# Moving two normalisations to ScalarE, the gates to another pair, and re-ordering the head of an attention and experts kernel

**Profile.** The page is one execution under the profiler, slowest core; times in us unless marked ns, Lnnn a source line. Parts: engine busy times, 40 slices in busy tenths (PEclk is TensorE's granted clock), DMA queues, the critical chain, the costliest instruction groups (busy, mean ns, idle before and its releaser), DMA issues. The chain is left out here.

```text
span 1811.2 us, 49104 instructions
## 1 busy us (share of the span) xinstructions
PE 1590.7 (88%) x18603; PEld 1117.1 (62%) x18604; DVE 1007.6 (56%) x2573; ACT 358.0 (20%) x771; POOL 853.5 (47%) x984
## 2 busy tenths in 40 slices
PE   3999999898989999998989899999981989888886
PEld 2676676676766667766666666666660555555454
DVE  4666565565656566656656565656564333333387
ACT  1121111111111112111111111111110444444211
POOL 4444444544444445444445444544452444444455
PEclk9999999998989899999999899999995999999998
DMA  4000000000000000000000000000002222222343
GB/s 169 2 20 11 23 11 23 14 20 14 19 14 19 14 21 30 11 23 11 23 14 20 14 19 16 22 27 11 23 12 85 56 65 63 62 65 62 97 160 137
DMA packets 58002, 68.72 MB, mean 38 GB/s; under 512 B 10177, under 2 KB 42307, under 8 KB 57569
## 3 DMA queue, kind: packets, MB, share of 16 engines
q1 hardware_dynamic: 49344, 48.79, 8.9%
q0 software_dynamic: 8480, 17.13, 2.9%
HBM read 37.74 MB, written 28.66 MB: 37 GB/s over the span
## 5 line engine op out<-in xcount | busy, mean ns | idle before, releaser
L450 POOL TENSOR_TENSOR qd<-q_sb,q_decay 128x512 f32<-128x512 f32 (+3 forms) x516 | 428.9, 861 | 493.6 <-ACT q_sb L398 480.2
L398 ACT ACTIVATE q_sb<-ps_qg,bq_sb 128x512 f32<-128x512 f32 x129 | 88.6, 687 | 833.9 <-PE ps_qg L239 833.9
L996 POOL DMA_INDIRECT y_dram<-ye,xs x136 | 133.6, 982 | 178.8 <-DVE ye L985 159.6
L248 PEld LDWEIGHTS ps_kv<-wv_sb,xnT 128*128 128x128 f32 x1032 | 128.0, 195 | 138.0 <-DVE kd L575 137.4
L747 DVE TENSOR_TENSOR att<-ps_a,mask 128x512 int32<-128x512 int32 x256 | 164.6, 684 | 55.3 <-PE ps_a L265 53.7
L248 PE MATMUL ps_kv<-wv_sb,xnT 128*128 128x128 f32 x1032 | 148.8, 288 | 47.1 <-DVE kd L575 47.1
L758 DVE SCALAR_TENSOR_TENSOR state<-state,pw,ps_s 64x256 f32<-64x256 f32 x256 | 122.5, 478 | 109.3 <-PE ps_s L283 107.4
L502 POOL DMA_INDIRECT xs_dram<-erows,slot x128 | 125.7, 982 | 120.6 <-DVE erows L678 82.6
L587 DVE TENSOR_TENSOR v_sb<-ps_kv,bv_sb 128x512 f32<-128x512 f32 x129 | 89.2, 691 | 165.6 <-PE ps_kv L248 165.6
L239 PE MATMUL ps_qg<-xnT,wq_sb 128*128 128x512 f32 x258 | 154.9, 684 | 2.3 <-issue 2.3
L265 PE MATMUL ps_a<-qd,kd 64*32 64x32 f32 (+3 forms) x8192 | 151.0, 247 | 5.6 <-issue 5.6
(11 more groups left out here) (173 smaller groups left out, 2182.6 us busy)
## 6 DMA issues: line engine op xcount, KB each, us to landing
xs<-xs_dram SPq DMA_DIRECT2D x144, 66.0 KB, 1.8
state<-y_dram SPq DMA_DIRECT2D x16, 512.0 KB, 3.7
x_in<-x SPq DMA_DIRECT2D x17, 256.0 KB, 2.7
x_res<-x SPq DMA_DIRECT2D x16, 256.0 KB, 2.8
x_dram<-erows SPq DMA_DIRECT2D x16, 256.0 KB, 2.6
kbar<-x_dram SPq DMA_DIRECT2D x16, 256.0 KB, 3.9
out<-v_sb SPq DMA_DIRECT2D x16, 256.0 KB, 2.0
xs_dram<-pad SPq DMA_DIRECT2D x39, 66.0 KB, 1.9
```

The costliest lines, as they stand in the source:

```text
L248: last = pe.matmul(ps_kv[:, b, :], xnT[:, b, :], wv_sb[:, p, :], start=True, stop=True)
L450: last = pool.tensor_tensor(qd[a][:, u], q_sb[:, u, :, BL * a:P], decay, ALU.mult)
L996: pool.indirect_dma_start(out=y_dram, out_offset=bass.IndirectOffsetOnAxis(xs[:, v, P:P + 1].bitcast(U32), 0), in_=ye[:, v, :], in_offset= ...
```

**Old kernel.**

| | before |
|---|---|
| median of 3 runs | 1805.13 us (1804.28 to 1807.75) |
| profiled execution, its own time | 1813.35 us |
| its span in the trace | 1811.2 us |
| busy: PE, DVE, POOL, ACT | 88%, 56%, 47%, 20% of the span |
| mean granted clock of TensorE | 0.945 of full speed |
| V matmuls (L248), idle time of TensorE before them, by kd on VectorE | 47.1 us in all |

**Task.**

```python
def _layernorm(x, eps=1e-05):
    m = jnp.mean(x, -1, keepdims=True); v = jnp.var(x, -1, keepdims=True)
    return (x - m) / jnp.sqrt(v + eps)

def attention(x):
    xn = layer_norm(x) * gamma + beta
    Q, K, V = xn @ WQ.T + bQ, xn @ WK.T + bK, xn @ WV.T + bV     # in heads of 64
    gate, alpha = silu(xn @ Wg.T + bg), sigmoid(alpha_logit)
    for t in time:                                               # for each head
        h = alpha[:, None] * h + k[t][:, None] * v[t][None, :]
        o[t] = q[t] @ h
    return x + (o * gate) @ WO.T + bO

def experts(x):
    w, idx = top_k(softmax(x @ rw + rb), 2); w = w / sum(w)
    shared = (silu(x @ sw1) * (x @ sw2)) @ sw3
    routed = sum(w[e] * ((silu(x @ ew1[e]) * (x @ ew2[e])) @ ew3[e]) for e in idx)
    return shared + routed

x = _layernorm(x + attention(x))
x = _layernorm(x + experts(x))
```

**Patch.** Both normalisations of the attention phase go from VectorE (subtract, multiply) to ScalarE (an activation with scale and bias per token); GpSimd computes the bias as minus mean times root. The gates of the chosen experts are computed in pair 5, after kd, and not at the end of pair 4. In the head the constants are loaded through two queues with several semaphores in place of one, the activation table is loaded early, the first root goes ahead of alpha on GpSimd, and the tables are built in fewer steps.

```diff
         def _(sp):
             sp.dma_start(flat(x_in), x[0]).then_inc(x_loaded, 16)
-            for dst, src in loads:
-                sp.dma_start(flat(dst), src).then_inc(consts, 16)
+            sp.dma_start(flat(logit), alpha_logit).then_inc(logit_loaded, 16)
+            for dst, src in small:
+                sp.dma_start(flat(dst), src).then_inc(small_loaded, 16)
...
         def _(act):
+            def normalise(dst, src, shift, root, tells):
+                for b in range(NB):
+                    last = act.activation(dst[:, b, :], src[:, b, :], ACT.Identity, bias=shift[:, b:b + 1], scale=root[:, b:b + 1])
+                last.then_inc(tells, 1)
+
+            def x_normalise(i):
+                act.wait_ge(x_rstd, i + 1)
+                act.wait_ge(xT_ready, i)
+                normalise(xhat, x_in, xbias, rstd, xhat_done)
+
+            def z_normalise(i):
+                act.wait_ge(z_rstd, i + 1)
+                act.wait_ge(x1_saved, 16 * i + 16)
+                act.wait_ge(scattered, 16 * NB * TOPK * i + 16)
+                normalise(x1, z, zbias, rstd1, x1_done)
...
-            act.wait_ge(consts, ALL_CONSTS)
+            act.dma_start(flat(wq_sb), wq).then_inc(qk_loaded, 16)
+            act.dma_start(flat(wk_sb), wk).then_inc(qk_loaded, 16)
+            for dst, src in loads:
+                act.dma_start(flat(dst), src).then_inc(consts, 16)
+            act.wait_ge(pool_const, 3)
+            act.activation(warm[:], mhalf[:], ACT.Silu)
+            x_normalise(0)
+            act.wait_ge(small_loaded, 16 * len(small))
             x_copy(0)
...
                     projections(n + 1, (p + 1) % NP, 1 - u)
+                    if p == 1 and not first:
+                        z_normalise(g - 1)
+                    if p == 5:
+                        x_normalise(g + 1)
...
                 pool.tensor_tensor(shifted[:], stats[:, :, 1], eps[:], ALU.add).then_inc(step, 1)
-                pool.wait_ge(step, i + 1)
-                pool.tensor_tensor(result[:], shifted[:], mhalf[:], ALU.pow).then_inc(tells, 1)
+                pool.tensor_tensor(negative[:], zero4[:], stats[:, :, 0], ALU.subtract).then_inc(step, 1)
+                pool.wait_ge(step, 3 * i + 2)
+                pool.tensor_tensor(result[:], shifted[:], mhalf[:], ALU.pow).then_inc(step, 1)
+                pool.wait_ge(step, 3 * i + 3)
+                pool.tensor_tensor(shift[:], negative[:], result[:], ALU.mult).then_inc(tells, 1)
...
+            reciprocal_root(x_shifted, x_stats, 0, mv, ve, rstd, xneg, xbias, x_rstd)
             pool.wait_ge(tables, 1)
-            pool.tensor_tensor(alpha[:], euler[:], logit[:], ALU.pow).then_inc(pool_tables, 1)
-            reciprocal_root(x_shifted, x_stats, 0, mv, ve, rstd, x_rstd)
+            pool.tensor_tensor(alpha[:], euler[:], negated[:], ALU.pow).then_inc(pool_tables, 1)
...
-            dve.wait_ge(consts, ALL_CONSTS)
-            dve.tensor_scalar(logit[:], logit[:], -1.0, None, ALU.mult).then_inc(tables, 1)
             x_statistics(0)
             dve.wait_ge(x_parts, 1)
             aggregate(bst, mv, x_stats)
+            dve.wait_ge(logit_loaded, 16)
+            dve.tensor_scalar(negated[:], logit[:], -1.0, None, ALU.mult).then_inc(tables, 1)
...
-                if 2 * m <= BL:
-                    then(dve.tensor_tensor(k_decay[:, :, BL - 2 * m:BL - m], k_decay[:, :, BL - m:BL], by, ALU.mult))
+            for i in range(5, 7):
+                m = 1 << i
+                by = pw[:, i, 0].unsqueeze(2).to_broadcast([P, NP, m])
+                then(dve.tensor_tensor(q_decay[:, :, m:2 * m], q_decay[:, :, 0:m], by, ALU.mult))
+                if i == 5:
+                    then(dve.tensor_copy(k_decay[:], q_decay[:, :, BL:0:-1]))
             dve.nop().then_inc(tables_done, 1)
-            x_normalise(0)
...
                 dve.tensor_tensor(hots[:], hot[:, :, 0, :], hot[:, :, 1, :], ALU.add).then_inc(hots_done, 1)
 
+            def gates(i):
                 dve.wait_ge(w2_done, i + 1)
                 dve.tensor_scalar(den[:], w2u[:], 1.0, None, ALU.add).then_inc(den_done, 1)
...
-                    if p == 5:
-                        x_normalise(g + 1)
                     if p < NP - 1:
                         k_decayed(n + 1, p + 1, 1 - u)
+                        if p == RANKS and not first:
+                            gates(g - 1)
                         v_biased(n + 1, p + 1, 1 - u)
...
-                        if p == 1 and not first:
-                            z_normalise(g - 1)
```

More of the change, by code:

```diff
@@ L85, in attention_and_experts @@
         mhalf = sb("mhalf", [P, NB])
+        warm = sb("warm", [P, NB])
         eps = sb("eps", [P, NB])
@@ L89, in attention_and_experts @@
         alpha = sb("alpha", [P, NP])
-        pw = sb("pw", [P, 10, NP])
+        negated = sb("negated", [P, NP])
+        zero4, xneg, xbias, zneg, zbias = (sb(n, [P, NB]) for n in ("zero4", "xneg", "xbias", "zneg", "zbias"))
+        pw = sb("pw", [P, 10, 2, NP])
         k_decay = sb("k_decay", [P, NP, BL])
@@ L142, in attention_and_experts @@
         consts, x_loaded, xres_loaded = sem("consts"), sem("x_loaded"), sem("xres_loaded")
+        logit_loaded, small_loaded, qk_loaded = sem("logit_loaded"), sem("small_loaded"), sem("qk_loaded")
         tables, pool_tables, dve_step = sem("tables"), sem("pool_tables"), sem("dve_step")
@@ L166, in attention_and_experts @@
         x_parts, z_parts = sem("x_parts"), sem("z_parts")
-        loads = [(wq_sb, wq), (wk_sb, wk), (wv_sb, wv), (wg_sb, wg), (wo_sb, wo), (bq_sb, bq), (bk_sb, bk), (bg_sb, bg),
-                 (gamma_sb, gamma), (beta_sb, beta), (logit, alpha_logit), (rw_sb, rw),
-                 ]
+        small = [(gamma_sb, gamma), (beta_sb, beta), (bq_sb, bq), (bk_sb, bk), (bg_sb, bg)]
+        loads = [(wg_sb, wg), (wv_sb, wv), (wo_sb, wo), (rw_sb, rw)]
         experts = [(s1_sb, s1), (s2_sb, s2), (s3_sb, s3), (up_sb, e_up), (down_sb, e_down)]
@@ L306, in _ @@
             x_transposes(0)
-            pe.wait_ge(consts, ALL_CONSTS)
+            pe.wait_ge(qk_loaded, 32)
             pe.wait_ge(xnT_done, 1)
             project_q(0, 0)
+            pe.wait_ge(consts, ALL_CONSTS)
             project_kgv(0, 0)
@@ L431, in _ @@
                 group(g)
+            z_normalise(G - 1)
             keep_x1T(G - 1)
@@ L436, in _, with reciprocal_root @@
         def _(pool):
-            def reciprocal_root(step, stats_ready, i, stats, shifted, result, tells):
+            def reciprocal_root(step, stats_ready, i, stats, shifted, result, negative, shift, tells):
                 pool.wait_ge(stats_ready, i + 1)
                 pool.tensor_tensor(shifted[:], stats[:, :, 1], eps[:], ALU.add).then_inc(step, 1)
-                pool.wait_ge(step, i + 1)
-                pool.tensor_tensor(result[:], shifted[:], mhalf[:], ALU.pow).then_inc(tells, 1)
+                pool.tensor_tensor(negative[:], zero4[:], stats[:, :, 0], ALU.subtract).then_inc(step, 1)
[3 more added lines that the diff above has]
+                pool.tensor_tensor(shift[:], negative[:], result[:], ALU.mult).then_inc(tells, 1)
             def q_decayed(n, p, u):
@@ L456, in _ @@
             pool.memset(mhalf[:], -0.5).then_inc(pool_const, 1)
+            pool.memset(zero4[:], 0.0)
             pool.memset(euler[:], 2.718281828459045).then_inc(pool_const, 1)
@@ L510, in group @@
                     if p == 1 and not first:
-                        reciprocal_root(z_shifted, z_stats, g - 1, mv1, ve1, rstd1, z_rstd)
+                        reciprocal_root(z_shifted, z_stats, g - 1, mv1, ve1, rstd1, zneg, zbias, z_rstd)
                     q_decayed(n + 1, (p + 1) % NP, 1 - u)
@@ L525, in group @@
                     if p == 4:
-                        reciprocal_root(x_shifted, x_stats, g + 1, mv, ve, rstd, x_rstd)
+                        reciprocal_root(x_shifted, x_stats, g + 1, mv, ve, rstd, xneg, xbias, x_rstd)
             group(0, first=True)
@@ L530, in _ @@
                 group(g)
-            reciprocal_root(z_shifted, z_stats, G - 1, mv1, ve1, rstd1, z_rstd)
+            reciprocal_root(z_shifted, z_stats, G - 1, mv1, ve1, rstd1, zneg, zbias, z_rstd)
             second_weights(G - 1)
@@ L553, in aggregate @@
                 last.then_inc(tells, 1)
[L555 to L559, removed]
             def x_statistics(i):
@@ L563, in x_statistics @@
                 statistics(x_in, bst, x_parts)
[L565 to L568, removed]
             def k_decayed(n, p, u):
@@ L600, in _ @@
             dve.wait_ge(pool_tables, 2)
-            then(dve.tensor_scalar(logit[:], alpha[:], 1.0, None, ALU.add))
-            then(dve.reciprocal(pw[:, 0], logit[:]))
-            for i in range(7):
+            then(dve.tensor_scalar(pw[:, 0, 1], alpha[:], 1.0, None, ALU.add))
+            then(dve.reciprocal(pw[:, 0, 0], pw[:, 0, 1]))
+            for i in range(4):
                 then(dve.tensor_tensor(pw[:, i + 1], pw[:, i], pw[:, i], ALU.mult))
```

(37 more changed lines are left out.)

**Effect.** The edit saved 4.2% of the run time.

The changed kernel takes 1730.68 us (median of 4 runs, 1729.5 to 1731.22), the kernel before on the same chips 1806.44 us (1804.28 to 1812.32): a ratio of 0.9575, with a 95% interval of 0.9551 to 0.9599, so 72 to 81 us less. The traced executions lie further apart, 1729.0 and 1811.2 us of span, 82.2 us; the traced execution of before is itself 6.9 us above its median.

What follows compares the result with a forecast made beforehand. In the loop over 16 groups TensorE was taken as the limit, waiting where VectorE comes late. The terms, 1805 - 73 (pair 5) - 10 (head) + 0.5 (phase end), gave about 1722 us, 8 in 10 between 1708 and 1740.

Steps and rivals of the forecast that it cites:

- VectorE runs four normalising steps, 2.41 us, ahead of kd (its eviction of K), and TensorE waits for kd: Pair 5: VectorE normalises x between masks and kd (2.41 us), so TensorE idles 3.01 us and then runs slower.
- The gates' wait for GpSimd goes behind kd, so VectorE reaches kd in time: Pair 5: with the gates' wait behind kd and normalising on ScalarE, VectorE reaches kd before TensorE finishes its gate projection.
- Pair 5 falls by 4.6 us, sixteen times, 73 us: Loop: pair 5 drops from 14.10 to 9.5 us, 4.6 us less in each of 16 groups, 73 us.
- Moving the normalising of z, the last group's result, brings nothing: Pair 1: normalising z delays no visible matmul, so moving it to ScalarE gains nothing.
- ScalarE, in order, could hold up its evictions and give pair 1 a stall: Waits on ScalarE delay Q and gate evictions; pair 1 stalls, pair 5 keeps its stall: 1868 us; slower given 0.03.
- The head gains 10 us: Head: early constants and root bring the first qd from 31.36 us to about 21 us, 10 us gained.
- The end of the first phase loses under 1 us: End of the first phase: the longer root costs under 1 us, entered in the sum as 0.5.
- The sum: Whole kernel: 1805 - 73 - 10 + 0.5, about 1722 us.

**Why the prediction was right in its time and wrong in its mechanism.**

The main cause of the measured gain is that the normalising of x (the next group's input) left VectorE in pair 5, the stretch of each of the 16 groups in which TensorE, VectorE and GpSimd work on the sixth pair of heads: with that part alone put back, the changed kernel took 1805.5 us, against 1730.7 with it on ScalarE, and pair 5 took 223.2 us over the 16 groups, against 147.8. And what made it so dear there was GpSimd, which at that time multiplies Q by its decays (qd, four instructions): with the normalising on VectorE in the same place but qd held back until it was done, the kernel took 1746.8 us.

- **VectorE runs four normalising steps, 2.41 us, ahead of kd (its eviction of K), and TensorE waits for kd.** The place and the wait were right, the reason was not: this is the step that failed. The four steps are 1.1 us of work; beside qd, each ended 0.08 us after one of its four instructions, so that kd started when qd ended, also in the kernel in which VectorE came to this place earlier. The prediction took 2.41 us from the row as the work's own time. That the same operation took 340 ns for z and 754 ns (median) for x in the kernel before was there to be read. Taking the steps away from VectorE cures either cause, which is why the time came out near all the same; that it did says nothing for the reason given.
- **The gates' wait for GpSimd goes behind kd, so VectorE reaches kd in time.** It does: no wait for kd is left in the loop. On top of the move of x this is worth some 7 us (1737.7 us with the gates alone put back), and nothing was seen of it while x was normalised beside qd.
- **Pair 5 falls by 4.6 us, sixteen times, 73 us.** The traces say 69.2 us, 4.3 us each, 47.1 of them idle time. The term was taken from one pair of 14.10 us, but the sixteen have 10.9 (the first group, which idles 1.9 us) and 12.5 to 15.7 us, by how long the clock stayed low after the same idle 3.0 us. The length after was forecast at 9.5 us and is 9.27.
- **Moving the normalising of z, the last group's result, brings nothing.** With z back on VectorE alone the kernel took 1728.2 us: right.
- **ScalarE, in order, could hold up its evictions and give pair 1 a stall.** It did not: pair 1 takes 141.3 us over the 16 groups in both traces.
- **The head gains 10 us.** The first scores start 9.3 us earlier, and each step came about where it was put: the root at 12.8 us, the first qd at 21.3. With the head's change alone the kernel gained 5.9 us in its medians (4.0 to 8.5 by the interval of the ratio): this term was too large, and where the rest of the earlier start went stays open.
- **The end of the first phase loses under 1 us.** From the start of z's last moments (mean and variance) to the end of the normalising it takes 3.99 us in place of 3.08: right.
- **The sum.** Forecast were 82.5 us less by the terms, timed 75.8 us less, and 82.2 between the two traced executions. Parts of that are the terms of pair 5 and of the head, each some 4 us too large; pairs 0 and 7, of which the sum had nothing, came out 6.8 us shorter in the trace and hide it there, while the time from the experts' first matmul to the end took 1.8 us more (413.6 against 411.8). The terms were taken from an execution of 1813 us and subtracted from a median of 1805; executions of the kernel before ran from 1803.5 to 1813.7 us. How much pair 5 costs in a median execution no trace shows, so that the sum came within 9 us of the time is in part luck.

**What to carry to other kernels.**

When the same instruction takes twice as long in one place as in another, look which GpSimd instruction runs beside it before you take the longer time for work: the cure may be a wait that keeps the two apart, and not a faster engine. ScalarE, to which the work went here, is slower at it (482 ns a step against 340). A piece of work costs what it delays: the normalisations of x and of z were the same four steps, and putting back the one cost 75 us and the other nothing. And take a term from all its repeats, and the base from the same execution.

**What the runs showed of the hardware.**

- VectorE's tensor_scalar with input and output in SBUF did not end before the GpSimd instruction that was under way: qd's four instructions (1.27, 1.00, 0.73 and 0.45 us in the kernel before) set the ends of four steps that take 1.12 us together with qd held back, while qd itself took 3.31 us with them and 3.33 without. The Trainium skill, page "SBUF — State Buffer", section "Who interferes with whom", says of a VectorE instruction in a two-port mode, which by it tensor_scalar can enter, and GpSimd: "Whoever issues first gets the shared pair for the whole instruction; the other **fully blocks** (not throttle)." For qd the traces agree, with a turn for VectorE after each of the four instructions, and each step ending 0.08 us behind one; in which mode the steps ran no row shows.
- A fill seems to be enough: in the head of the changed kernel a VectorE tensor_scalar on 128x8 elements, started at 7.11 us beside GpSimd's two fills of the states, took 5.74 us; it takes 0.17 us in the kernel before, where it starts after the fills. It got no turn between the two fills: the second started at 9.28 us, after it, and it ended at 12.85, 0.03 us behind the second. So by the starting times order alone did not decide, other than in the quoted sentence; why stays open. Not every VectorE instruction was held: the four for the moments of x took 0.87 us beside the first fill, as in the kernel before. The 5.74 us cost nothing there, as alpha comes behind the same fills on GpSimd.
- kd, which reads one input from PSUM, took 0.75 us beside qd and away from it. The small product of the gates, with two inputs in SBUF, took 0.71 us beside qd and 0.17 us away from it (in the kernel before), so moving the gates put them beside qd, where there was room for it: no wait for kd came of it in the loop.
- Idle time has a second price that is not its own: after the same 3.01 us of idle TensorE the matmuls of a pair took 0.2 to 3.4 us more than in the changed kernel (PE busy 9.47 to 12.67 us, against 9.27 with no gap). The 0.2 us came at a clock of 1.00, and also with the shorter waits of 0.30 and 0.73 us (9.47 us each), so it goes with the wait and not with the clock; the rest came where the granted clock fell to 0.88 or 0.78 over the pair. After 0.30 and 0.73 us it stayed at 1.00 in every group.
